# A two-layer graph attention network with routed experts: edge counting and edge lists moved under the first stage, attention terms stored in parts, smaller first batches

## The chip, the cores and the metric

The program runs on one core of one Trainium2 chip (the chip has eight). The metric is device time in microseconds (us); the result compares medians of several runs taken on the same chip.

## What is computed

The reference takes 10000 nodes with 512 features and 20000 directed edges (5000 random pairs in both directions and one loop per node), sorted by destination. A second set of loops is added inside. Cut to what matters:

```
def gat_conv(x, src, dst, W, att_src, att_dst, bias):
    h = (x @ W).reshape(N, HEADS, HID)              # 4 heads of 256
    a_src = sum(h * att_src, -1); a_dst = sum(h * att_dst, -1)
    e = leaky_relu(a_src[src] + a_dst[dst], 0.2)
    alpha = softmax of e over the edges of each dst
    return segment_sum(alpha[:, :, None] * h[src], dst) + bias
h = relu(gat_conv(layernorm(x), W1, ...))            # 512 -> 1024
h = relu(gat_conv(h, W2, ...))                       # 1024 -> 1024
x = x + h @ fcW + fcb
x = x + ffn(layernorm(x))                            # 8 experts, Sinkhorn gates, top 1250 tokens each
```

## The kernel before

All products are split in a high and a low part (three matmuls for one). Nodes are worked in 79 tiles of 128. Each engine has its own program, written out by hand; they meet at semaphores and, between the stages, at the counter `phase`, which every engine raises and then waits for.

**First stage** (`all_steps`, L87; one step per tile). SyncE (SP) loads a tile of x and stores the tile of h = layernorm(x) @ W1 that is done (`step`, L587). VectorE (DVE) normalises (`normalise`, L1487), copies a third of h and the eight attention terms of the tile into the table `att[0]` (L1520, L1521), makes the low part `xT_lo` (L1511), makes one-hot tests of two columns of the edge table (`one_hots`, L1474, six instructions) and takes the statistics of the next tile (L1470). TensorE (PE) does 4 transposes, 2 counting products of those one-hots (`counts`, L1120) and 36 products (L1142 to L1144) per tile. The 158 columns of edges are so counted over all 79 steps: how many loops and how many other edges each node has. Beside this GpSimd (POOL) scatters the 158 columns of edges into the DRAM table `packed`, sorted by node (`scatter`, L740: two copies L746 and L747, then an indirect DMA L750, at most four of them in flight), and then prepares W2 and fcW (L766 to L788: load, split, attention products).

**Between the stages.** After step 79 PE sums the counts over a tile, DVE builds `table` (where each tile's edges begin in `packed`; L1534 to L1561), and SP writes the whole of `att[0]`, 79 tiles of 128 rows of 36 bytes, to DRAM (`att_rows`, L592). When that has landed, the next stage begins.

**First layer** (`gat_layer(0)`; steps -6 to 81, one per tile). `BATCHES` (L46) groups tiles: 2, 2, 3, then 8 each, 12 groups in all. For a group SP reads per tile the start from `table` and loads the list of its edges from `packed` in two DMAs (`lists`, L601, L608 to L610); DVE makes indices from it (`index`, L1593); POOL fetches the attention terms of the sources and destinations of each tile by four indirect DMAs (`att_of`, L811; all of POOL's fetches have line L807); DVE and PE turn them into softmax shares in four stages (`pack_terms` L1613, `shift_terms`, `find_shares`, `keep_shares`; on PE `turn_terms` L1254, `turn_counts`, `turn_shares`), which `stage_of` (L516) places at steps: for the first group -6 to -3, for the second all four at -1, for the third 0, 0, 1, 1, for the others 6 to 3 steps ahead of their first tile. Per tile POOL then gathers rows of h (`rows_of`, L825: `near_h`, `near_q`), ACT and DVE weigh them, PE sums them by node (L1238 to L1247), DVE adds the node's own row (`gathered`), PE transposes (L1204), ACT and DVE split (L999, L1764), and PE multiplies by W2 (L1179 to L1181). POOL's order at the start is: attention of tiles 0 and 1, rows of tiles 0 and 1, attention of tiles 2 to 6, then per step -2, -1, 0 attention of 3, 3, 2 tiles and one tile's rows, from step 1 one tile of each. At the end `att_rows[1]` is stored whole (L697), and its landing opens the second layer.

**Second layer** (`gat_layer(1)`). The same with fcW in place of W2, with the residual, a layernorm (its power is done by POOL, `power`, L834) and the gate's product; the lists and indices are those of the first layer, the groups are the same. Then routing and experts, which the diff does not touch.

Columns of edges are counted two per step:

```
for u in range(2):
    j, slot = bass.ds(2 * t.n + u, 1), 2 * t.s + u
    dve.tensor_scalar(hot_lo[:, slot, :], iota[:], e_lo[:, j], None, ALU.is_equal)
    dve.tensor_scalar(hot_hi[:, slot, 0:TT], iota[:, 0:TT], e_hi[:, j], e_self[:, j], ALU.is_equal, ALU.mult)
    dve.tensor_scalar(hot_hi[:, slot, TT:2 * TT], iota[:, 0:TT], e_hi[:, j], e_other[:, j], ALU.is_equal, ALU.mult)
```

Of the kernel before, what the change touches and what calls it, by code (L numbers as in the profile page):

```python
# [13 lines left out]
P = 128  # L14
# [9 lines left out]
TT = 84  # L24
# [21 lines left out]
BATCHES = [(0, 2), (2, 2), (4, 3)] + [(t, 8) for t in range(7, NT, 8)]  # L46
# [40 lines left out]
def all_steps(body, before, after=0, tiles=NT):  # L87
    for i in range(-before, tiles + after):
        body(lambda d, i=i: Tile(i // 2, i % 2 + d) if 0 <= i + d < tiles else None)


def gnn_ffn_kernel(nc, x, src, dst, W1, att_src1, att_dst1, b1, W2, att_src2, att_dst2, b2, fcW, fcb,
                   gate_w, experts, out):
    ctx = ExitStack()
    with ctx:
# [44 lines left out]
        fc_lo = sbw("fc_lo", [P, KH * D], F32R)  # L140

# [16 lines left out]
        e_hi = sbe("e_hi", [P, EC])  # L158
        e_lo = sbe("e_lo", [P, EC])
# [9 lines left out]
        pos_col = sbe("pos_col", [P, 4, 1], I32)  # L169
        row_col = sbe("row_col", [P, 4, 2], I32)  # L170
        hot_lo = sbe("hot_lo", [P, 4, P], BF16)
        hot_hi = sbe("hot_hi", [P, 4, 2 * TT], BF16)
# [33 lines left out]
        col_copied = sem("col_copied")  # L206
# [24 lines left out]
        ix = sbg("ix", [P, 2, NT, 2], I32)  # L231
        at_tile = sbg("at_tile", [P, 2, NT])
        off_tile = sbg("off_tile", [P, 2, NT])
        off_half = sbg("off_half", [P, NT])
        drop = sbg("drop", [P, 2, NT])
        src_ok = sbg("src_ok", [P, 2, NT, 1], I32)
        dst_ok = sbg("dst_ok", [P, 2, NT, 1], I32)
        src_half = sbg("src_half", [P, NT, 1], I32)
        half_int = sbg("half_int", [P, 1], I32)
        half_no = sbg("half_no", [P, 1])  # L240
# [23 lines left out]
        at_wide = sbg("at_wide", [P, NT])  # L264
        half_step = sbg("half_step", [P, 1])
# [49 lines left out]
        ix_got = [sem("ix_got0"), sem("ix_got1")]  # L315
        index_ready = sem("index_ready")
# [63 lines left out]
        m_gated = sem("m_gated")  # L380
        gat.close()
# [125 lines left out]

        def tiles_in_slot(n, b):
# [27 lines left out]
        def overfull(eng, n, body):  # L536
# [11 lines left out]
            with eng.If(full > 0):  # L548
                with eng.Fori(0, NT - 1) as t:
                    tile(t, P)  # L550
                tile(NT - 1, LAST)

        @block.sync
        def _(sp):
# [16 lines left out]

            def store_h1(t):
# [23 lines left out]
            sp.wait_ge(att_stored, 16)  # L596
# [3 lines left out]
            def gat_layer(n):  # L600
                def lists(b):  # L601
                    if n == 1 or not 0 <= b < len(BATCHES):
                        return
                    if b >= 2:
                        sp.wait_ge(index_ready, b - 1)
                    a, m = BATCHES[b]
                    for t in range(a, a + m):
                        first = sp.value_load(table[0:1, 0, t:t + 1], min_val=0, max_val=E)  # L608
                        sp.dma_start(ix[:, 0, t, :], packed[bass.ds(first, C0), :]).then_inc(ix_got[b % 2], 16)
                        sp.dma_start(ix[:, 1, t, :], packed[bass.ds(first + C0, C1), :].rearrange("(o r) w -> o r w", o=1).to_broadcast((HEADS, C1, 2))).then_inc(ix_got[b % 2], 16)  # L610

# [1540 lines left out]
```

## Time and profile before

| | us |
|---|---|
| median of 3 runs (3346.18 to 3351.24) | 3348.87 |
| the profiled execution | 3353.46 |
| its span, first to last instruction | 3351.7 |
| busy: PE, DVE, POOL, ACT | 2839.5 (85%), 2346.9 (70%), 1605.2 (48%), 917.8 (27%) |
| mean granted TensorE clock (1.00 is 2.4 GHz, 0.50 is 1.2 GHz) | 0.924 |

The stages follow each other in time, so the share of an engine over the whole span says little; the table of stretches gives busy time and granted clock for each stage. In a timeline or a chain a row has the start and the length in us; the bracket behind it is how long the engine had stood idle and what ended that. PEld is the weight load of TensorE, SPq, DVEq and POOLq the sequencers of the engines. A stage is limited by what its engines wait for in that stage.

### The profile page before, as it was taken

The page shows a single profiled execution, that of the slowest core. Times are in us where ns is not written, and L with a number is a line of the kernel's source. Part 1 is how long each engine was busy: PE and PEld are TensorE (multiplying, and loading weights), DVE is VectorE, ACT ScalarE, POOL GpSimd, SP SyncE. Part 2 cuts the span into 40 slices and gives each one's busy share as a digit, 9 for nine tenths or more (in the row PEclk, how much of TensorE's full clock was granted, in tenths as well). Part 3 has the DMA queues.
Part 4 walks back from the last instruction along what each step waited for, and adds up shares of the span by engine and source line. Part 5 has one row for each costly group of instructions (what it writes and reads, how often), then busy time and mean ns, then how long its engine had stood idle before and what let it go on. Part 6 is the DMA issues. An engine that isn't in the chain of part 4 may idle for free.

```text
span 3351.7 us, 51546 instructions
## 1 busy us (share of the span) xinstructions
PE 2839.5 (85%) x16913; PEld 2554.1 (76%) x16915; DVE 2346.9 (70%) x6269; ACT 917.8 (27%) x1787; POOL 1605.2 (48%) x1934
## 2 busy tenths in 40 slices
PE   3999988069999999999999259999999999126998
PEld 3999988059999999999999147777777777115777
DVE  6777887266766676676665368787888886687663
ACT  1222211012222222222221024444444443201333
POOL 5665676463344434444210566665655521004776
PEclk9999999579999999999999579999999999557999
DMA  3333334523344443443332535555555553204888
GB/s 108 124 127 130 122 125 142 46 75 109 105 114 119 116 115 97 118 114 111 119 115 65 55 102 166 165 167 167 162 160 173 156 171 122 101 0 84 142 143 136
DMA packets 219841, 401.06 MB, mean 120 GB/s; under 512 B 95634, under 2 KB 95886, under 8 KB 219576
## 3 DMA queue, kind: packets, MB, share of 16 engines
q1 hardware_dynamic: 139176, 262.47, 25.9%
q0 software_dynamic: 80400, 135.28, 17.9%
q8 instruction: 139, 2.28, 0.3%
q14 instruction: 126, 1.03, 0.1%
HBM read 291.24 MB, written 145.82 MB: 130 GB/s over the span
## 4 chain that ended last, share of the span: by engine, by line
PE 63%; DVE 16%; POOL 5%; issue 5%; DVEq 4%; DMA 4%; SPq 2%; ACT 1%; POOLq 0%; ACTq 0%
PE ps L1179 10%; PE ps L1181 9%; PE ps L1180 9%; PE ps L1190 4%; PE ps L1204 3%; PE ps L1191 3%; PE ps L1192 3%; PE ps L1142 3%; PE ps L1143 3%; PE ps L1144 3%; PE ps L1238 2%; PE ps L1240 2%; PE ps L1239 2%; POOL out_dram L926 2%; DMA att_rows<-att 1%
## 5 line engine op out<-in xcount | busy, mean ns | idle before, releaser
L1179 PE MATMUL ps<-w_hi,act_hi 128*128 128x344 f32 x1896 | 623.5, 329 | 0.0
L1180 PE MATMUL ps<-w_lo,act_hi 128*128 128x344 f32 x1896 | 607.0, 320 | 0.0
L1181 PE MATMUL ps<-w_hi,act_lo 128*128 128x344 f32 x1896 | 606.4, 320 | 0.0
L807 POOL DMA_INDIRECT near_h<-h_rows,src_ok x158 | 160.9, 1018 | 601.8 <-DVEq L1727 569.9
L807 POOL DMA_INDIRECT src_att<-att_rows,src_ok x316 | 308.2, 975 | 205.6 <-issue 95.4
L985 ACT ACTIVATE msg_hi<-near_h,alpha_t 128x256 fp32r<-128x256 f32 x632 | 269.9, 497 | 462.6 <-PE ps L1247 404.8
L1179 PEld LDWEIGHTS ps<-w_hi,act_hi 128*128 128x128 f32 x1896 | 357.8, 189 | 2.7
L1181 PEld LDWEIGHTS ps<-w_hi,act_lo 128*128 128x128 f32 x1896 | 357.5, 189 | 0.0
L1180 PEld LDWEIGHTS ps<-w_lo,act_hi 128*128 128x128 f32 x1896 | 357.4, 188 | 0.0
L807 POOL DMA_INDIRECT dst_att<-att_rows,dst_ok x316 | 314.0, 994 | 88.6 <-issue 88.6
L999 ACT ACTIVATE act_hi<-ps 128x1024 fp32r<-128x1024 f32 x158 | 162.0, 1025 | 675.9 <-PE ps L1204 675.9
L1142 PE MATMUL ps<-w_hi,xT_hi 128*128 128x344 f32 x948 | 311.2, 328 | 0.0
L1143 PE MATMUL ps<-w_lo,xT_hi 128*128 128x344 f32 x948 | 306.3, 323 | 0.0
L1144 PE MATMUL ps<-w_hi,xT_lo 128*128 128x344 f32 x948 | 304.9, 322 | 0.0
L1764 DVE SCALAR_TENSOR_TENSOR act_lo<-ps,act_hi 128x1024 fp32r<-128x1024 f32 x158 | 193.5, 1225 | 141.7 <-ACT act_hi L999 132.7
L1721 DVE SCALAR_TENSOR_TENSOR msg_lo<-near_h,alpha_t,msg_hi 128x256 fp32r<-128x256 f32 x632 | 263.0, 478 | 21.1 <-ACT msg_hi L985 20.4
L1190 PE MATMUL ps<-fc_hi,act_hi 128*128 128x512 f32 x632 | 277.3, 439 | 0.0
L1752 DVE SCALAR_TENSOR_TENSOR gathered<-own,own_share,ps 128x256 f32<-128x256 f32 x632 | 261.7, 476 | 15.0
L1191 PE MATMUL ps<-fc_lo,act_hi 128*128 128x512 f32 x632 | 260.5, 412 | 0.0
L1192 PE MATMUL ps<-fc_hi,act_lo 128*128 128x512 f32 x632 | 259.5, 411 | 0.0
L750 POOL DMA_INDIRECT packed<-row_col,pos_col x158 | 160.1, 1013 | 136.0 <-POOL row_col L747 131.2
L1777 DVE TENSOR_TENSOR result<-ps,bias_row 128x344 f32<-128x344 f32 (+1 forms) x237 | 121.0, 510 | 117.1 <-PE ps L1181 114.4
(363 smaller groups left out, 6190.2 us busy)
## 6 DMA issues: line engine op xcount, KB each, us to landing
own<-h_rows SPq DMA_DIRECT2D x158, 512.0 KB, 4.2
h_rows<-h_out SPq DMA_DIRECT2D x79, 512.0 KB, 2.9
h_rows<-result SPq DMA_DIRECT2D x79, 512.0 KB, 5.3
x_in<-in_x_dram SPq DMA_DIRECT2D x78, 256.0 KB
x_plus<-in_x_dram SPq DMA_DIRECT2D x78, 256.0 KB, 3.8
out_dram<-result SPq DMA_DIRECT2D x78, 256.0 KB, 3.1
xn_rows<-result SPq DMA_DIRECT2D x78, 256.0 KB, 3.8
ew_raw<-in_L_ffn_experts_dram SPq DMA_DIRECT2D x8, 1024.0 KB, 12.8
```

Of the source, the lines that this page charges most:

```text
L807: pool.indirect_dma_start(out=to, out_offset=None, in_=rows_of, in_offset=bass.IndirectOffsetOnAxis(ap=index, axis=0), bounds_check=end, o ...
L985: done = act.activation(msg_hi[:, c], near_h[:, g % 2, c], ACT.Copy, scale=alpha_t[:, s, j * HEADS + m:j * HEADS + m + 1])
L1142: pe.matmul(cols, xT_hi[:, t.s, a], w1_hi[:, k, w], start=(k == 0), stop=False)
L1143: pe.matmul(cols, xT_hi[:, t.s, a], w1_lo[:, k, w], start=False, stop=False)
L1144: mm = pe.matmul(cols, xT_lo[:, t.s, a], w1_hi[:, k, w], start=False, stop=(k == KD - 1))
L1179: pe.matmul(cols, act_hi[:, g % 2, a], w2_hi[:, k, w], start=(k == 0), stop=False)
L1180: pe.matmul(cols, act_hi[:, g % 2, a], w2_lo[:, k, w], start=False, stop=False)
L1181: mm = pe.matmul(cols, act_lo[:, g % 2, a], w2_hi[:, k, w], start=False, stop=(k == KH - 1))
L1190: pe.matmul(bank(0), act_hi[:, g % 2, a], fc_hi[:, w], start=False, stop=False)
L1191: pe.matmul(bank(0), act_hi[:, g % 2, a], fc_lo[:, w], start=False, stop=False)
L1192: mm = pe.matmul(bank(0), act_lo[:, g % 2, a], fc_hi[:, w], start=False, stop=(k == KH - 1))
L1721: dve.scalar_tensor_tensor(msg_lo[:, c], near_h[:, g % 2, c], alpha_t[:, s, j * HEADS + m:j * HEADS + m + 1], msg_hi[:, c].bitcast(F32), A ...
```

## The change

Four columns of edges are counted per step, so that counting ends with step 39; the test of loop or other edge is folded into a code (`e_code`), so a column takes two vector instructions, not three. Totals and `table` are made in steps 40 to 42. The scatter is unrolled, with its copies gone (the DMA takes its columns from the edge table itself). SP begins the lists at step 44, one tile per step, for 32 tiles, after it has waited for the whole scatter; the rest follow in the first layer, two tiles per step. `att_rows` is stored in six parts, each when its tiles are done, in both layers. The groups are 2, 2, 3, 3, 4, 5, 7, then 8 (14 in all); the second group's four stages lie at -4 to -1. POOL fetches the attention of tiles 0 to 3 first, then clears three buffers (first layer only), then rows of tiles 0 and 1, then per step three tiles of attention and one of rows until it is 14 tiles ahead.

```diff
-BATCHES = [(0, 2), (2, 2), (4, 3)] + [(t, 8) for t in range(7, NT, 8)]
+BATCHES = [(0, 2), (2, 2), (4, 3), (7, 3), (10, 4), (14, 5), (19, 7)] + [(t, min(8, NT - t)) for t in range(26, NT, 8)]
+LISTS = [(t, min(8, NT - t)) for t in range(0, NT, 8)]
+PER_STEP = 4
+COUNT_STEPS = (EC + PER_STEP - 1) // PER_STEP
+LIST_STEP = COUNT_STEPS + 4
+LISTED = 32
+ATT_STORES = [[(50, 0, 24), (54, 24, 48), (62, 48, 60), (70, 60, 68), (77, 68, 75), (NT + 1, 75, NT)],
+              [(24, 0, 23), (48, 23, 46), (66, 46, 64), (74, 64, 72), (78, 72, 76), (NT + 1, 76, NT)]]
...
-            if b == 0:
-                return (-6, -5, -4, -3)[stage]
-            if b == 1:
-                return -1
-            if b == 2:
-                return (0, 0, 1, 1)[stage]
+            if b < 3:
+                return ((-6, -5, -4, -3), (-4, -3, -2, -1), (-1, 0, 1, 1))[b][stage]
...
-            def step(s):
+            def step(s, i):
                 store_h1(s(-1))
                 load_x(s(4))
+                for part, (when, _, last) in enumerate(ATT_STORES[0]):
+                    if when == i:
+                        if part == 0:
+                            sp.wait_ge(parts_ready, 2)
+                        sp.wait_ge(h1_right, last)
+                        att_store(0, part)
+                if i == LIST_STEP:
+                    for m in range(4):
+                        sp.wait_ge(scattered[m], 16 * ((EC + 3 - m) // 4))
+                    sp.wait_ge(table_ready, 1)
+                if 0 <= i - LIST_STEP < LISTED:
+                    list_of(i - LIST_STEP)
             all_steps(step, 4, 1)
-            sp.wait_ge(parts_ready, 2)
-            sp.dma_start(att_rows[0].rearrange("(t p) a -> p t a", p=P), att[0][:, 0:NT, :]).then_inc(att_stored, 16)
+            sp.wait_ge(h1_right, NT)
+            att_store(0, len(ATT_STORES[0]) - 1)
...
                     store(i - 1)
+                    for t in (LISTED + 2 * i, LISTED + 2 * i + 1):
+                        if n == 0 and LISTED <= t < NT:
+                            list_of(t)
+                    for part, (when, _, last) in enumerate(ATT_STORES[1]):
+                        if n == 0 and when == i:
+                            att_store(1, part)
...
-            def scatter(k, c, wait):
-
-                slot = c % 4
-                if wait is not None:
-                    pool.wait_ge(scattered[slot], wait)
-                    pool.sem_inc(passed, 1)
-                pool.tensor_copy(pos_col[:, slot, :], e_pos[:, bass.ds(2 * k + c, 1)]).then_inc(col_copied, 1)
-                pool.tensor_copy(row_col[:, slot, :], e_row[:, bass.ds(2 * k + c, 1), :].rearrange("p o w -> p (o w)")).then_inc(col_copied, 1)
-                pool.wait_ge(col_copied, 2 * (2 * k + c) + 2)
...
+            for c in range(EC):
+                if c >= 4:
+                    pool.wait_ge(scattered[c % 4], 16 * (c // 4))
+                pool.indirect_dma_start(out=packed, out_offset=bass.IndirectOffsetOnAxis(ap=e_pos[:, c:c + 1], axis=0),
+                                        in_=e_row[:, c, :], in_offset=None, bounds_check=packed_end, oob_is_err=False).then_inc(scattered[c % 4], 16)
...
-                for t in range(2):
+                for t in range(4):
                     att_of(t, src_ok, src_att)
                     att_of(t, dst_ok, dst_att)
+                if n == 0:
+                    pool.memset(near_h[:], 0.0)
+                    pool.memset(near_q[:], 0.0)
+                    pool.memset(x_plus[:], 0.0)
+                    pool.drain()
                 rows_of(0)
                 rows_of(1)
...
+                done = 4
                 for i in range(-2, NT + 1):
+                    upto = min(i + 14, 3 * i + 12) + 1
+                    if upto - done > 1:
                         power(i - 1)
...
-                for u in range(2):
-                    j, slot = bass.ds(2 * t.n + u, 1), 2 * t.s + u
...
+                for u in range(columns_of(t.n)):
+                    j, slot = PER_STEP * t.n + u, PER_STEP * t.s + u
+                    dve.tensor_scalar(hot_lo[:, slot, :], iota[:], e_lo[:, j:j + 1], None, ALU.is_equal)
+                    dve.tensor_scalar(hot_hi[:, slot, :], iota_code[:], e_code[:, j:j + 1], None, ALU.is_equal)
...
+                if i == COUNT_STEPS:
+                    count_nodes()
+                if i == COUNT_STEPS + 2:
+                    count_tiles()
+                for k, (a, m) in enumerate(LISTS):
+                    if a + m <= LISTED and LIST_STEP + a + m + 1 == i:
+                        index(k)
...
+                    for k, (a, m) in enumerate(LISTS):
+                        if n == 0 and a >= LISTED and (a + m - 1 - LISTED) // 2 + 2 == i:
+                            index(k)
```

`count_nodes`, `count_tiles` and `index` hold the instructions that stood behind the first stage and in the first layer (L1534 to L1561, L1593), with five small ones for the half of a partition added; `list_of` is the body of `lists` for one tile.

## Rows read from the trace of the kernel before

**Rows 1.** Stretches by stage: us, busy of PE, PEld, DVE, ACT, POOL (instructions), clock, DMA share, GB/s.

```profile
53.50:382.20 328.70, 328.19 (x2187) 326.58 (x2185) 252.65 (x883) 81.87 (x206) 195.83 (x429) 1.00 0.38 126
382.20:583.20 201.00, 178.76 (x1127) 171.08 (x1125) 167.05 (x436) 39.15 (x105) 140.38 (x175) 0.97 0.39 129
583.20:693.10 109.90, 14.17 (x54) 9.33 (x53) 39.18 (x162) 9.05 (x18) 46.44 (x53) 0.52 0.43 45
693.10:756.70 63.60, 49.82 (x286) 46.57 (x285) 38.11 (x105) 11.42 (x23) 43.95 (x44) 0.89 0.32 90
...
1843.90:1923.00 79.10, 13.19 (x52) 8.49 (x52) 25.87 (x91) 6.97 (x15) 40.02 (x41) 0.55 0.53 53
```

**Rows 2.** DVE's groups of instructions, 60 to 375 us: busy, mean ns | idle before.

```profile
L1511 DVE TENSOR_TENSOR xT_lo<-ps,xT_hi 128x512 fp32r<-128x512 f32 x50 | 34.6, 692 | 25.1 <-ACT xT_hi L954 24.7
...
L1494 DVE SCALAR_TENSOR_TENSOR ln_step<-ln_mv,ln_rstd 128x1 f32<-128x1 f32 x50 | 8.1, 162 | 4.4 <-issue 0.4
```

**Rows 3.** The same view, 382 to 583 us.

```profile
L1494 DVE SCALAR_TENSOR_TENSOR ln_step<-ln_mv,ln_rstd 128x1 f32<-128x1 f32 x25 | 26.2, 1048 | 2.0
...
L1482 DVE TENSOR_SCALAR hot_lo<-iota,e_lo 128x128 bf16<-128x128 f32 x52 | 16.5, 317 | 0.0
```

**Rows 4.** DVE's timeline: the first one-hot of a step and what follows the last.

```profile
206.97 0.28 DVE L1482 TENSOR_SCALAR hot_lo<-iota,e_lo 128x128 bf16<-128x128 f32 x1
...
208.58 0.69 DVE L1470 BATCH_NORM_STATS2 ln_stats<-x_in 128x6 f32<-128x512 f32 x1
```

**Rows 5.** All that touches the table packed: durations in ns, first and last start; landing.

```profile
L750 POOL DMA_INDIRECT packed<-row_col,pos_col x158: 982/987/1774, 13.0 to 363.0; - x158
...
DMA to landing us min/median/max: 6.2/6.4/6.5
```

**Rows 6.** POOL's timeline: the last instruction of its weight preparation.

```profile
583.04 0.32 POOL L788 TENSOR_TENSOR w_lo<-wa_f,w_hi 128x64 fp32r<-128x64 f32 x1 [0.15 <-issue]
```

**Rows 7.** DVE's timeline behind the first stage: first and last of counts and table.

```profile
583.92 0.25 DVE L1534 TENSOR_SCALAR self_count<-ps 128x84 f32<-128x84 f32 x1
...
588.51 0.25 DVE L1561 TENSOR_SCALAR table<-table,full_scan 1x84 int32<-1x84 int32 x1
```

**Rows 8.** The chain of waits: start, us, what it is.

```profile
584.81 23.33 DMA att_rows<-att
...
697.58 4.01 DMA near_q<-h_rows,src_half
...
1848.43 22.05 DMA att_rows<-att
```

**Rows 9.** POOL's timeline at the start of the first layer.

```profile
608.29 1.80 POOL L791 MEMSET near_h<- 128x2048 f32 x1 [24.93 <-SPq L597]
...
618.01 1.11 POOL L807 DMA_INDIRECT src_att<-att_rows,src_ok  x1 [4.94 <-DVEq L1611]
...
623.24 1.01 POOL L807 DMA_INDIRECT src_att<-att_rows,src_ok  x1 [0.31 <-issue]
...
680.52 1.01 POOL L807 DMA_INDIRECT src_att<-att_rows,src_ok  x1 [21.35 <-DVEq L1634]
```

**Rows 10.** DVE's timeline there: first group packed, its shares kept, the wait for lists.

```profile
632.54 0.17 DVE L1625 TENSOR_TENSOR edge_terms<-src_att,dst_att 128x16 f32<-128x16 f32 x1 [1.67 <-DMA dst_att<-att_rows,dst_ok]
...
645.17 0.17 DVE L1694 COPY alpha_t<-ps 128x8 f32<-128x8 f32 x1
...
669.23 0.18 DVE L1600 TENSOR_TENSOR at_tile<-ix,tile_base 128x16 f32<-128x16 f32 x1 [16.80 <-DMA ix<-packed]
```

**Rows 11.** The chain of waits in the second layer: rows of tile 2.

```profile
1927.38 1.01 POOL near_h L807
```

**Rows 12.** Stretches of layer 1, then 2: plain steps, then steps with a group (columns as rows 1).

```profile
800.00:842.40 42.40, 42.40 (x268) 41.16 (x268) 26.43 (x57) 10.61 (x21) 17.76 (x19) 1.00 0.39 110
856.50:901.00 44.50, 44.50 (x281) 42.21 (x281) 33.47 (x82) 11.07 (x22) 17.52 (x19) 1.00 0.41 109
2016.50:2057.10 40.60, 40.60 (x217) 33.34 (x216) 33.15 (x92) 19.32 (x37) 25.84 (x27) 1.00 0.55 166
2057.10:2107.50 50.40, 45.86 (x230) 36.51 (x229) 41.25 (x124) 19.82 (x38) 28.24 (x30) 0.93 0.52 160
```

More of the change, by code:

```diff
@@ L88, in all_steps @@
     for i in range(-before, tiles + after):
-        body(lambda d, i=i: Tile(i // 2, i % 2 + d) if 0 <= i + d < tiles else None)
+        body(lambda d, i=i: Tile(i // 2, i % 2 + d) if 0 <= i + d < tiles else None, i)
 def gnn_ffn_kernel(nc, x, src, dst, W1, att_src1, att_dst1, b1, W2, att_src2, att_dst2, b2, fcW, fcb,
@@ L534, in backwards, with overfull @@
             return a[:, ::-1]
-        def overfull(eng, n, body):
+        def overfull(eng, n, body, after=None):
             full = eng.value_load(table[0:1, 4, TT - 1:TT], min_val=0, max_val=NT)
@@ L551, in overfull @@
                 tile(NT - 1, LAST)
+                if after is not None:
+                    after()
         @block.sync
@@ L570, in _, with att_store, list_of @@
                 sp.dma_start(att_vec[:, m, :], a.rearrange("(o h) c -> o (h c)", o=1).to_broadcast((P, H))).then_inc(att_in[1], 16)
+            def att_store(n, part):
+                _, a, b = ATT_STORES[n][part]
+                sp.dma_start(att_rows[n][a * P:b * P, :].rearrange("(t p) a -> p t a", p=P), att[n][:, a:b, :]).then_inc(att_stored, 16)
+            def list_of(t):
+                k = t // 8
+                if t % 8 == 0 and k >= 2:
+                    sp.wait_ge(index_ready, k - 1)
+                first = sp.value_load(table[0:1, 0, t:t + 1], min_val=0, max_val=E)
+                sp.dma_start(ix[:, 0, t, :], packed[bass.ds(first, C0), :]).then_inc(ix_got[k % 2], 16)
+                sp.dma_start(ix[:, 1, t, :], packed[bass.ds(first + C0, C1), :].rearrange("(o r) w -> o r w", o=1).to_broadcast((HEADS, C1, 2))).then_inc(ix_got[k % 2], 16)
             def store_h1(t):
@@ L600, in gat_layer @@
             def gat_layer(n):
[L601 to L610, printed above, removed]
                 def own_rows(t):
@@ L673, in gat_layer @@
                     sp.dma_start(gate_cols[:], gate_w[0].rearrange("(k p) e -> p k e", p=P)).then_inc(small_in, 16)
-                    for b in range(2):
-                        lists(b)
                     for m in range(2):
                         sp.dma_start(bias_row[:, m, :], (b1, b2)[m].rearrange("(o n) -> o n", o=1).to_broadcast((P, H))).then_inc(bias_in, 16)
-                    lists(2)
                 for t in range(2):
@@ L681, in gat_layer @@
                 for i in range(-2, NT + 2):
-                    for b in range(3, len(BATCHES)):
-                        if BATCHES[b][0] - 20 == i or (i == -2 and BATCHES[b][0] - 20 < i):
-                            lists(b)
                     x_rows(i + 1)
@@ L790, in _ @@
             pool.wait_ge(phase, 5)
-            pool.memset(near_h[:], 0.0)
-            pool.memset(near_q[:], 0.0)
             pool.memset(src_att[:], 0.0)
@@ L1522, in right, with count_nodes @@
                 dve.drain().then_inc(h1_right, 1)
-            def step(s):
+            def count_nodes():
+                dve.wait_ge(parts_summed, 2)
+                dve.tensor_scalar(self_count[:], bank(7)[:, 0:TT], 1.0, None, ALU.add)
+                dve.tensor_copy(other_count[:], bank(7)[:, TT:2 * TT])
+                dve.drain()
+                for n in range(2):
+                    dve.tensor_copy(att[n][:, :, 2 * HEADS], self_count[:])
+                dve.drain().then_inc(parts_ready, 1)
@@ L1525, in step @@
+            def step(s, i):
                 normalise(s(2))
@@ L1896, in gat_layer @@
                 if n == 0:
-                    for b in range(3):
-                        index(b)
                     dve.wait_ge(bias_in, 32)
@@ L1914, in gat_layer @@
                         (pack_terms, shift_terms, find_shares, keep_shares)[stage](b)
-                    for b in range(3, len(BATCHES)):
-                        if max(BATCHES[b][0] - 18, -2) == i:
-                            index(b)
+                    for k, (a, m) in enumerate(LISTS):
+                        if n == 0 and a >= LISTED and (a + m - 1 - LISTED) // 2 + 2 == i:
+                            index(k)
                 overfull(dve, n, overfull_tile)
```

219 lines of the change are left out of this document (102 added, 117 removed).

## The prediction

> **What bounds the kernel now.** I read the stretches by stage first, then the chain of waits at the two seams, then DVE and POOL inside them. In the first stage PE is never idle up to 382 us; a tile is 42 matmuls (36 products, 4 transposes, 2 counts), so the stretch holds 2187/42 = 52.1 tiles at 6.31 us. From 382 us on, when POOL prepares W2, a tile costs 201.0/(1127/42) = 7.49 us, 1.18 more [rows 1]. Then come 110 us with PE busy for 14 and the clock granted at 0.52, nearly always the lower level of 1.2 GHz, and a start-up of 63.6 us for three tiles [rows 1] that take 42.4 once the layer runs full [rows 12]. There is a second such hole of 79 us before layer 2 [rows 1]. In the holes no engine is the limit: one store of the attention table takes 23.33 and 22.05 us [rows 8], POOL and DVE wait 21.35 and 16.80 us for lists [rows 9, 10]. What shortens them shortens the kernel; the full stretches of layer 1 (PE busy 42.40 of 42.40 us [rows 12]) can only grow.
>
> **First stage.** The 158 counting products only move, from two to four a step, so PE alone would need 79 x 6.31 = 498.5 us, from 53.5 to 552. The rest is what DVE can't hide.
> Before 382 us DVE waits 24.7 us in 50 steps for xT_hi, 0.49 a step [rows 2]: its own chain is 6.31 - 0.49 = 5.8 us. Six one-hot instructions take 208.58 - 206.97 = 1.61 us [rows 4]. Eight would take 2.15 at the same price, 0.54 more, against the 0.49 spare and the two further matmuls of PE's step; below, two-thirds of the instructions per column at a wider tile give no gain I would count. Taken: 0.4, hidden, in steps 0 to 39; with POOL's preparation beside it, not.
> That preparation blocks DVE by 7.49 - 5.8 = 1.7 us a step, and the block lies in the layernorm chain, not in the one-hots: L1494 goes from 162 to 1048 ns, hot_lo stands at 317 [rows 2, 3]. From step 40 on the one-hots are gone: 5.8 - 1.6 + 1.7 = 5.9 us, under PE's 6.2. So the 1.18 us a tile disappear as soon as counting is over.
> When does the preparation run? It takes from the last scatter at 363.0 [rows 5] to 583.3 [rows 6], 220 us. The scatter goes at (363.0 - 13.0)/157 = 2.23 us now. Without the copies it is held by four in flight and a landing of 6.4 us [rows 5], 1.6 us each, or by its issue of 0.99 plus the 0.3 that POOL leaves between fetches [rows 9]; bounds 1.3 and 2.23, taken 1.65: end at 274 + 6. Preparation then lies at 280 to 500, steps 35 to 68. Five of these steps still count: 5 x (5.8 + 0.4 + 1.7 - 6.5) = 7 us. Counts and table take 4.8 us on DVE [rows 7], index blocks and five added instructions some 6 more by the same prices per instruction, in steps with 0.3 us to spare; of 0 to 11 us I take 6. The five store parts put up to 24/79 of 23.33 us = 7 us of DMA work ahead of an x load on SP's queue; x is loaded a step early, so between 0 and 10, taken 3. SP's two list DMAs and table read per tile come after the step's own load and store, which they do not hold up while SP has time left. The stage ends at 552 + 16 = 568, not 583.2: **-15 us**. The preparation, which ends with the stage now, will end long before it.
> The wait added at step 44 stands before SP's stores of h and loads of x; with the scatter done at 280 and step 44 at 54 + 44 x 6.3 + 7 = 338, it costs nothing.
>
> **First seam.** Stage end to phase was 608.1 - 583.2 = 24.9 us. The last part has 4 of 79 tiles, 1.2 us of 23.33, beside the landing of the last h store: I take 5 (3 to 8). **-20 us**. By the Trainium skill, page "DMA: Bandwidth & Descriptors", section "Anatomy of one DMA", a DMA has about 2 us of fixed cost whatever its size, which speaks against splitting a store: by it the last part takes 2 us more than by its rows, and the seam would be 2 us longer; no row here has a store this small.
>
> **Start of layer 1.** Count from the phase (608.2 before). Tile 0's products began at +84.9, tile 3's at +148.5 [rows 1]. Now POOL starts its fetches at about +2 (lists and indices are there; before +9.8 [rows 9]), four tiles of four fetches at (623.24 - 618.01) = 5.23 each end at +23. Clearing near_h, near_q and x_plus moves behind them, 3.6 us by the 1.80 of near_h [rows 9] and sizes of 2048, 1024 and 1024 elements; rows of tiles 0 and 1 go out at +27 to +32, near_q of tile 0 lands 4.0 us later [rows 8], at +32. A group's shares take 645.17 - 632.54 = 12.6 us [rows 10]; group 0's fetches are in at +16, so its shares at +29 are not last. From shares and rows to the first product it took 693.1 - 645.2 = 47.9 us, of which 16.8 was the list wait [rows 10] and 12.6 group 1's chain, squeezed into step -1 and now spread over -4 to -1. That leaves 18.5: first product at +51 (bounds: +47 and +64, if group 1's chain stays exposed). The next three tiles took 63.6; group 2 no longer has to be packed inside step 0, but its last two stages and the packing of group 3 still sit in step 1. Between 42.4 and 63.6 I take 55. What is late next is POOL: at 3 x 5.23 + 2.6 = 18.3 us a step, rows of tiles 2 to 5 go out at +50, +68, +87 and +105, each some 10 us ahead of the sums that want them. Tile 3 at +106: **-42 us**.
> Two more groups: 44.5 - 42.4 = 2.1 us of PE transposes each [rows 12], **+4 us**. SP's lists, two tiles a step, and DVE's six index blocks lie under PE in layer 1 as nine did before.
>
> **Second seam.** 22.05 us of store become a part of 3 tiles in 79 beside the last h store, about 1 us: **-21 us** (18 to 22).
>
> **Layer 2.** Rows of tile 2 go out at 1927.38, 56.6 us after the seam ended at 1870.8 [rows 8, 11]. In the new order 7 tiles of attention and two pairs of rows stand ahead, 7 x 5.23 + 2 x 2.6 = 42 us, so the start gains some 15. But a group costs 50.4 - 40.6 = 9.8 us here, where DVE is the longer chain and the clock falls to 0.93 [rows 12]; that price hardly depends on the group's size, since its instructions run over edges in the free dimension. Two more groups: 19.6, less what they share with the start-up. Taken: **+2 us** (-15 to +10).
>
> Sum: -15 - 20 - 42 + 4 - 21 + 2 = -92 us. Against the profiled execution's 3353.46 that is 3261; the median of the runs lies 4.6 lower, so the forecast is 3256.
>
> **Rivals.**
> A. The vector engine's blocks don't shrink with its work: the preparation slows 220/7.49 = 29 tiles by 1.18 each, 34 us, and the 11 of table and indices come on top, 45 in place of 16. For it: DVE and POOL then meet at other instants than now. Against: the blocks lie in the layernorm chain and the slack behind them grows by 1.6. 3285.
> B. Nothing leaks (-9), and the extra groups of layer 2 hide in its start-up (-17): 3230. For it: PE is idle there anyway. Against: the groups of tiles 14 and 19 lie in steps 8 to 16, when the layer runs full.
> C. Slower than before. Without the copies the scatters come closer together, and if their landing grows with that, SP's wait at step 44 stops x loads and h stores, hence PE, and the preparation starts late. With scatters done at X, the seam is at about X + 225 (220 of preparation, 5 of seam) instead of 573. It eats all 92 us when X = 440, a pace of 2.7 us, a landing of 10.8. At twice today's landing, X = 519, 171 us more: 3427. Against: 158 landings lie between 6.2 and 6.5 [rows 5], with three in flight already.
> D. Every scatter is issued as slowly as the slowest now, 1774 ns, 0.79 more than the median [rows 5]: pace 2.4, X = 392, seam at 617, 44 later: 3300. Some scatters meet such a delay already, most don't. The Trainium skill, page "SBUF — State Buffer", section "SBUF: two separate sides", says that a DMA issued from POOL cannot have its descriptors written while DVE holds the shared port pair in a two-port mode; by that rule the time would be this rival's, and the median of 987 ns bears it out for few scatters only.
>
> **Numbers.** Forecast 62% (its own range 3238 to 3274), A 13%, B 16%, C 4%, D 5%. A measurement of this kernel can tell about 0.2% (7 us) from no change; only C, beyond its point, is not faster: faster 0.95, same 0.01, slower 0.04. The range 3226 to 3290 holds A, B and the forecast with its bounds, and leaves out C, D and what little of A lies above.
>
> **What would show it.** The last scatter should start near 274, counting end near 315, the stage near 568, with a tile at 6.2 to 6.5 us while POOL prepares W2; the two stores at the seams should be gone from the chain; tile 3 of layer 1 should begin some 106 us after the seam, with no wait for ix. In layer 2 there should be two more groups of 9.8 us each and an earlier start. If SP waits at step 44, or POOL's preparation ends the stage, C or D is right; if tiles stay at 7.5 after step 40, A.

## The result and the profile after

The changed kernel takes 3303.69 us (median of 4 runs, 3298.86 to 3311.58) against 3350.05 for the kernel before: ratio 0.9857, interval 0.9843 to 0.9872, 46 us less. The forecast was 94 less: the sign was right, the size half, and the time lies above the range. All times below are of the profiled executions (3298.86 us here, span 3297.1) unless a median or a ratio is named.

First the stretches, cut at the changed kernel's own stage ends, with the columns of [rows 1]. The first stage stands in four parts: counting alone; counting beside GpSimd's preparation of W2; the table; the rest. Then come the first seam with the start of layer 1, its first three tiles, and the second seam.

```profile
53.50:234.20 180.70, 180.70 (x1230) 179.85 (x1229) 143.34 (x534) 44.18 (x112) 130.34 (x133) 1.00 0.39 124
234.20:338.50 104.30, 83.04 (x482) 79.69 (x481) 93.14 (x203) 15.87 (x43) 76.05 (x102) 0.87 0.32 104
338.50:403.00 64.50, 55.15 (x348) 54.50 (x347) 55.91 (x115) 13.73 (x36) 47.16 (x62) 0.92 0.38 123
403.00:596.10 193.10, 192.19 (x1258) 191.12 (x1256) 112.25 (x364) 47.76 (x121) 17.64 (x15) 1.00 0.49 138
596.10:653.90 57.80, 13.63 (x51) 8.90 (x51) 30.73 (x103) 8.94 (x18) 39.78 (x43) 0.55 0.28 79
653.90:709.40 55.50, 48.56 (x287) 45.86 (x286) 37.51 (x103) 11.54 (x23) 42.42 (x43) 0.91 0.32 84
1799.80:1854.00 54.20, 14.32 (x51) 9.30 (x51) 26.95 (x94) 7.38 (x17) 36.68 (x38) 0.53 0.27 80
```

Read against [rows 1]: the hole ahead of layer 1 went from 109.9 to 57.8 us, its first three tiles from 63.6 to 55.5, the hole ahead of layer 2 from 79.1 to 54.2. That is what was forecast. But the first stage ends at 596.1, not at 583.2 as before and not at 568 as forecast. The loss is in the second and third line. A counting step has 44 matmuls, so 104.3 us hold 11 steps of 9.5 us; alone, a step takes 180.70/(1230/44) = 6.46 by this count.

More views say what meets there. First all that touches `packed`, to hold against [rows 5]:

```profile
L773 POOL DMA_INDIRECT packed<-e_row,e_pos x158: 966/970/1107, 13.0 to 215.9; - x158
...
DMA to landing us min/median/max: 6.2/6.3/6.4
```

The scatter now ends at 216; a pace of (215.9 - 13.0)/157 = 1.29 us, which is the issue of 0.97 and 0.3 between two. The landing line is not a scatter's, here or in [rows 5]. It tells of those DMAs of the view whose landing was found, and these are the two stores that fill `packed` ahead of the scatter; in the kernel before, each by its own line:

```profile
L733 POOL DMA_DIRECT2D packed<-nowhere x1: 787/787/787, 4.7 to 4.7; - x1
...
DMA to landing us min/median/max: 6.5/6.5/6.5
...
L734 POOL DMA_DIRECT2D packed<-nowhere x1: 604/604/604, 5.4 to 5.4; - x1
...
DMA to landing us min/median/max: 6.2/6.2/6.2
```

A scatter lands sooner. The fifth waits for the first, and so on, so four paces of 1.29 leave a landing 5.2 us at most; the semaphore counts in the trace come about 2.1 us after the start of the issue in most scatters, 4.9 in the slowest that has them all. The waits for one come to 1.8 us in all 158. So the landing held next to nothing, and the preparation starts at 220 (POOL's timeline) and meets the counting steps; it ends at 439.5:

```profile
220.35 0.59 POOL L784 DMA_DIRECT2D stage<-in_L_gnn_W_dram  x1 [3.45 <-DMA packed<-e_row,e_pos]
...
439.21 0.32 POOL L803 TENSOR_TENSOR w_lo<-wa_f,w_hi 128x64 fp32r<-128x64 f32 x1 [0.15 <-issue]
```

DVE's one-hot groups, 60 to 215 us (alone) and then 225 to 350 us (beside the preparation; L1513 is a small instruction of the layernorm chain):

```profile
L1498 DVE TENSOR_SCALAR hot_lo<-iota,e_lo 128x128 bf16<-128x128 f32 x96 | 29.5, 308 | 0.0
L1499 DVE TENSOR_SCALAR hot_hi<-iota_code,e_code 128x168 bf16<-128x168 f32 x96 | 29.2, 305 | 0.0
...
L1499 DVE TENSOR_SCALAR hot_hi<-iota_code,e_code 128x168 bf16<-128x168 f32 x47 | 33.3, 708 | 0.0
L1498 DVE TENSOR_SCALAR hot_lo<-iota,e_lo 128x128 bf16<-128x128 f32 x46 | 16.0, 347 | 0.0
...
L1513 DVE TENSOR_SCALAR ln_step<-ln_step 128x1 f32<-128x1 f32 x14 | 2.2, 154 | 1.1
```

In [rows 3] the one-hots stood untouched beside the preparation; here hot_hi more than doubles. Two timelines of the changed kernel, DVE and then POOL, show one such meeting, and one in the table:

```profile
334.93 2.48 DVE L1499 TENSOR_SCALAR hot_hi<-iota_code,e_code 128x168 bf16<-128x168 f32 x1
...
364.18 2.44 DVE L1554 TENSOR_SCALAR full_f<-tile_sum 1x84 f32<-1x84 f32 x1
...
334.88 2.42 POOL L800 TENSOR_TENSOR w_lo<-stage,w_hi 128x1024 fp32r<-128x1024 f32 x1 [0.21 <-issue]
...
364.17 2.39 POOL L788 TENSOR_TENSOR prod<-stage,att_vec 128x1024 f32<-128x1024 f32 x1
```

A test of 1 x 84 numbers takes 2.44 us because it began just behind a POOL instruction of 2.39, and lasts until that one ends. The Trainium skill, page "SBUF — State Buffer", section "SBUF: two separate sides", has the rule for this: some of VectorE's instructions share a pair of ports with GpSimd's, which one instruction holds to its end while the other stands. The trace agrees: DVE's ends at 366.62, POOL's at 366.56.

### The profile page after: what moved, and what is told of

Its sections match the earlier page's. It is cut to its first block, busy times and chain, and to the rows that moved or that the text cites. A ratio compares the mean times of both kernels' runs of the same rounds, so it can differ in the third digit from the quotient of the medians.

```text
span 3297.1 us, 50456 instructions
## 1 busy us (share of the span) xinstructions
PE 2853.2 (87%) x16962; PEld 2567.4 (78%) x16963; DVE 2353.6 (71%) x6224; ACT 920.7 (28%) x1791; POOL 1550.1 (47%) x1619
## 4 chain that ended last, share of the span: by engine, by line
PE 52%; issue 14%; DVE 13%; POOL 13%; POOLq 3%; DVEq 3%; DMA 2%; ACT 0%; SPq 0%; ACTq 0%
PE ps L1194 10%; PE ps L1196 9%; PE ps L1195 9%; POOL packed L773 4%; PE ps L1219 3%; PE ps L1205 3%; PE ps L1206 3%; PE ps L1207 3%; POOLq L793 3%; PE ps L1253 2%; PE ps L1255 2%; PE ps L1254 2%; POOL src_att L818 1%; POOL out_dram L940 1%; POOL x_tok L928 1%
## 5 line engine op out<-in xcount | busy, mean ns | idle before, releaser
L1779 DVE SCALAR_TENSOR_TENSOR gathered<-own,own_share,ps 128x256 f32<-128x256 f32 x632 | 261.6, 476 | 16.2 <-issue 1.4
L849 POOL TENSOR_TENSOR ln<-ln,half_neg 128x1 f32<-128x1 f32 x79 | 57.3, 725 | 288.5 <-DVE ln L1822 288.5
```

## The experiments

The theory after this reading: the loss is the overlap of the preparation with counting and table, not the counting itself. Rivals: each tile pays whatever it counts; the new one-hot form is at fault; the slow steps have another cause. A step's length below is the distance between the first products of two tiles. Unhindered, 40 counting steps at 6.43 and 39 others at 6.10, as they run where the preparation is away, end the stage at 53.5 + 495.1 = 548.6; a kernel's excess is its stage end less that. The changed kernel's is 47.5.

**Preparation after the table.**

```diff
             pool.wait_ge(att_in[1], 32)
+            pool.wait_ge(table_ready, 1)
```

> The changed kernel with one wait more: GpSimd starts the preparation of W2 only when the table is built (step 42). Theory (the preparation beside the counting steps and the table costs 34 + 11 us of the first stage): steps 28 to 38 fall from 9.5 to 6.43 us, no step of 15 us, the last product tile starts near 544 instead of 590; the preparation runs from about 330 to 550 without slowing the steps (6.1 to 6.2 us), the stage ends near 550, layer 1's phase comes near 555 instead of 601; about 3258 us. Rival 1 (the vector engine's blocks cost a tile 1.2 us whether it counts or not): 29 steps at 7.3, a gain of 12 us only, 3292. Rival 2 (the slow steps have nothing to do with the preparation): steps 28 to 38 stay at 9.5 and the time at 3304. Rival 3: the preparation now ends last, phase at 560 to 570, 3263 to 3273.

Measured: 3267.08 us, ratio 0.9726 (0.9694 to 0.9757), where the change had 0.9857. Its stretches, the second and last part of the first stage, then DVE's one-hots from 225 to 312 us and POOL's last preparing instruction:

```profile
235.00:338.50 103.50, 103.50 (x701) 103.07 (x700) 77.53 (x281) 25.62 (x65) 3.99 (x3) 1.00 0.38 128
...
403.00:560.60 157.60, 147.75 (x956) 144.97 (x956) 116.59 (x276) 35.45 (x93) 100.03 (x120) 1.00 0.53 150
...
L1500 DVE TENSOR_SCALAR hot_hi<-iota_code,e_code 128x168 bf16<-128x168 f32 x46 | 13.9, 303 | 0.0
L1499 DVE TENSOR_SCALAR hot_lo<-iota,e_lo 128x128 bf16<-128x128 f32 x46 | 12.9, 281 | 0.0
...
561.38 0.32 POOL L804 TENSOR_TENSOR w_lo<-wa_f,w_hi 128x64 fp32r<-128x64 f32 x1 [0.15 <-issue]
```

Every counting step is 6.43 again, and 103.5 us hold 701 matmuls, where 104.3 held 482. That settles the cause of the slow counting steps, and rival 2 falls. The stage ends at 560.6, excess 12.0, ten more than expected: 2.7 in one step behind an index block, 8 in steps 68 to 74. So "the rest is free once counting is over" was only nearly true, but rival 1's 1.2 us a tile is refuted too: most of these steps take 6.1. The preparation ends a microsecond behind the stage, so rival 3 names the right hour (the phase comes near 566) but not the cause: in the last kernels below the preparation ends 25 to 26 us ahead of the stage, and the phase still comes 5 us behind the stage.

The pair of stretches also splits the price. At 103.50/701 = 0.148 us a matmul, 482 are 71.2 us; beside the preparation PE was busy 83.0 at a granted clock of 0.87, and idle 21.3. Of the 33 us lost in the 11 steps 21 were waiting and 12 were products run, after such waits, partly at the lower level.

**Preparation after the counts**, the same line with `parts_summed` in place of `table_ready`, so that the table is built beside the preparation.

```diff
+            pool.wait_ge(parts_summed, 2)
```

> As the kernel with the preparation after the table, but it starts as soon as the last count is summed (step 40), so that the table at step 42 is built beside it. Theory: the counting steps are as fast as there (6.43), but the table's step is again some 9 us too long (15.1 in the changed kernel), so the stage ends near 559 and the time is 9 to 11 us above the other, about 3268; 34 us of the loss are the counting steps', 11 the table's. Rival: the table's step costs no more than its instructions alone (about 5 us hidden by the slack): same time as the other.

Measured: 3274.23 us, ratio 0.9759 (0.9725 to 0.9794). The stage ends at 571.7, 11.1 later than with the wait for the table, as expected; the shape is another. No step reaches 15 us; the longest is 9.7, and steps 43 to 60 take 7.3 in the mean. What they show is a rhythm, and it is the one of the kernel before. Six of its rows, a layernorm instruction in DVE's timeline, tile after tile:

```profile
415.48 0.65 DVE L1494 SCALAR_TENSOR_TENSOR ln_step<-ln_mv,ln_rstd 128x1 f32<-128x1 f32 x1
421.76 1.71 DVE L1494 SCALAR_TENSOR_TENSOR ln_step<-ln_mv,ln_rstd 128x1 f32<-128x1 f32 x1
430.44 0.81 DVE L1494 SCALAR_TENSOR_TENSOR ln_step<-ln_mv,ln_rstd 128x1 f32<-128x1 f32 x1
438.15 0.66 DVE L1494 SCALAR_TENSOR_TENSOR ln_step<-ln_mv,ln_rstd 128x1 f32<-128x1 f32 x1
444.44 1.65 DVE L1494 SCALAR_TENSOR_TENSOR ln_step<-ln_mv,ln_rstd 128x1 f32<-128x1 f32 x1
453.07 0.57 DVE L1494 SCALAR_TENSOR_TENSOR ln_step<-ln_mv,ln_rstd 128x1 f32<-128x1 f32 x1
```

The delays repeat every third tile, and 444.44 - 421.76 = 22.7 us, the length of one piece of W2. Three tiles fitted one piece, so the same instructions met each time, and 7.49 us a tile was a third of a piece. The mean of 1048 ns [rows 3] was a property of that rhythm, not of the instruction.

**Preparation where the prediction had it.**

```diff
+            pool.wait_ge(hot_used, 35)
```

> The changed kernel, with the preparation held until the 35th counting step's products are done, near 280 us, where the prediction had put its start (it was 220). It tells the number of overlapped counting steps from the price of one. If the price was right at 1.4 us and only the number wrong, the last four or five counting steps exceed 6.43 by 6 to 7 us in all, and the stage ends near 565. If a step costs 3.1 as it did in the changed kernel, they exceed it by 10 to 16, the table beside the preparation costs about 11 again, what leaks later 5 to 10: stage end 575 to 585, time about 3280. Rival (the rhythm of the two engines falls otherwise at another start): no excess in the counting steps, and the loss in steps 43 to 60, as where it began after the counts: stage end near 571.

Measured: 3280.24 us, ratio 0.9789 (0.9774 to 0.9804). The preparation starts at 274.9, and the stage ends at 578.7. POOL's first preparing instruction, then stretches from the first late step on:

```profile
274.90 0.59 POOL L785 DMA_DIRECT2D stage<-in_L_gnn_W_dram  x1 [57.35 <-PE ps L1140]
...
292.00:311.00 19.00, 15.74 (x97) 15.20 (x96) 16.88 (x38) 2.95 (x8) 13.49 (x17) 0.91 0.40 134
311.00:348.00 37.00, 31.21 (x204) 30.39 (x202) 31.89 (x73) 7.73 (x20) 28.31 (x40) 1.00 0.31 100
348.00:440.00 92.00, 83.19 (x516) 81.47 (x517) 79.26 (x158) 19.64 (x52) 64.45 (x85) 0.94 0.51 143
```

Only two counting steps are late, 10.05 and 8.82 us: 6.0 in all, 3.0 each. The forecast had 7 for the five beside the preparation; that sum was near, though no step cost its 1.4. The table costs 9.7 in two steps where 6 was forecast for table and indices, and some 12 leak behind it where the forecast had nothing. So even with the start that was forecast the stage ends 10.7 us later than the forecast's 568; the changed kernel's 596.1 is another 17.4, the price of starting 55 us earlier.

**The two one-hots of a column in the other order.**

```diff
-                    dve.tensor_scalar(hot_lo[:, slot, :], iota[:], e_lo[:, j:j + 1], None, ALU.is_equal)
                     dve.tensor_scalar(hot_hi[:, slot, :], iota_code[:], e_code[:, j:j + 1], None, ALU.is_equal)
+                    dve.tensor_scalar(hot_lo[:, slot, :], iota[:], e_lo[:, j:j + 1], None, ALU.is_equal)
```

> The changed kernel with the two one-hot tests of a column in the other order (hot_hi first, then hot_lo). In the counting steps beside the preparation hot_hi took 708 ns in the mean instead of 305, hot_lo 347 instead of 308. If the block goes by the form or the width (168 columns against 128), hot_hi stays near 700 and hot_lo near 350. If it goes by the place (the second of a pair meets GpSimd's request), hot_lo rises to about 700 and hot_hi falls to about 350. Time near 3304 either way, within 10 us.

Measured: 3303.97 us in its one run. DVE's groups, 225 to 340 us:

```profile
L1499 DVE TENSOR_SCALAR hot_lo<-iota,e_lo 128x128 bf16<-128x128 f32 x50 | 33.4, 669 | 0.0
L1498 DVE TENSOR_SCALAR hot_hi<-iota_code,e_code 128x168 bf16<-128x168 f32 x50 | 20.1, 402 | 0.0
```

The block goes with the place, not with the form: now the narrow test, second of its pair, is the one that stands. The new form is not at fault. By place in the step it is the second and the eighth of the eight tests that stand: 1.06 and 0.88 us in the mean in the changed kernel (the other six 0.32 to 0.50), 0.99 and 0.75 here (the others 0.30 to 0.47). Why these two are hit stays open.

**`att_rows` stored whole** at both seams.

```diff
-ATT_STORES = [[(50, 0, 24), (54, 24, 48), (62, 48, 60), (70, 60, 68), (77, 68, 75), (NT + 1, 75, NT)],
-              [(24, 0, 23), (48, 23, 46), (66, 46, 64), (74, 64, 72), (78, 72, 76), (NT + 1, 76, NT)]]
+ATT_STORES = [[(NT + 1, 0, NT)],
+              [(NT + 1, 0, NT)]]
...
+            sp.wait_ge(parts_ready, 2)
             att_store(0, len(ATT_STORES[0]) - 1)
```

> The changed kernel with att_rows stored whole at both seams, as before, all else as changed. Theory (the store's length is the seam): the first seam grows from 5.1 to 24.9 us (a store of 23.3 us in place of a part), the second by 22.05 less the 4.4 of the last part, 17.7: together +37, ratio to the changed kernel about 1.011. Rival 1: the five parts had slowed the first stage by taking SP's queue, so 3 to 7 us come back and the sum is +31 to +34. Rival 2 (the seams are held by something else, the preparation or the lists): under +10.

Measured: 3336.74 us, ratio 0.9957 (0.9944 to 0.997), 1.0101 of the changed kernel's, which is 33 us with some 7 either way. POOL's first instruction of the phase, in the changed kernel and here, then the last store ahead of layer 2 in the chain of waits, again of both:

```profile
601.21 0.34 POOL L806 MEMSET src_att<- 128x288 f32 x1 [161.68 <-SPq L633]
...
1799.98 4.38 DMA att_rows<-att
```

```profile
622.17 0.34 POOL L807 MEMSET src_att<- 128x288 f32 x1 [183.74 <-SPq L634]
...
1821.49 23.40 DMA att_rows<-att
```

With stage ends at 596.1 and 597.6 the first seam is 5.1 against 24.6 us; the second store is 4.4 against 23.4. Together 38.5, the expected 37. Rival 1's 31 to 34 lies within the times as well, but its cause doesn't show: the stage ends 1.5 us later without the five early parts, not 3 to 7 earlier.

**The old groups** (2, 2, 3, then eights), all else as changed.

```diff
-BATCHES = [(0, 2), (2, 2), (4, 3), (7, 3), (10, 4), (14, 5), (19, 7)] + [(t, min(8, NT - t)) for t in range(26, NT, 8)]
+BATCHES = [(0, 2), (2, 2), (4, 3)] + [(t, 8) for t in range(7, NT, 8)]
```

> The changed kernel with the twelve groups of before (2, 2, 3, then eights), all else as changed. Theory (a group has a price of its own: 2.1 us in layer 1, 9.8 in layer 2): layer 1 some 4 us shorter in its full stretch, layer 2 some 20 shorter, while the eight tiles of the fourth group need their attention by step 1, which costs each layer 5 to 10 us at its start: 3285 to 3295. Rival (the small groups pay at the start): both starts lose 20 us or more, the time is 3305 or above.

Measured: 3281.98 us, ratio 0.9776 (0.9745 to 0.9807): faster than with the change's own groups. Three stretches, first of the changed kernel, then of this one: three tiles at the start of layer 1, the rest of it, layer 2.

```profile
653.90:709.40 55.50, 48.56 (x287) 45.86 (x286) 37.51 (x103) 11.54 (x23) 42.42 (x43) 0.91 0.32 84
709.40:1799.80 1090.40, 1089.56 (x6865) 1049.34 (x6864) 748.42 (x1804) 267.53 (x529) 394.33 (x398) 1.00 0.40 110
1854.00:2783.90 929.90, 851.96 (x4359) 686.85 (x4358) 742.54 (x2164) 379.26 (x706) 493.58 (x515) 0.95 0.50 154
```

```profile
654.30:718.00 63.70, 50.23 (x286) 47.29 (x285) 37.56 (x102) 11.42 (x23) 48.83 (x49) 0.86 0.32 83
718.00:1804.50 1086.50, 1085.70 (x6841) 1047.53 (x6841) 734.46 (x1740) 266.66 (x527) 385.60 (x392) 1.00 0.40 110
1858.40:2771.50 913.10, 842.82 (x4335) 681.52 (x4334) 726.98 (x2099) 378.37 (x705) 494.64 (x516) 0.96 0.50 157
```

The small groups save 8.2 us at the start of layer 1 and cost 3.9 in its full stretch and 16.8 in layer 2: 12.5 lost. The profiled executions differ by 17.9; the rest of that lies behind layer 2, in the routing, which took 507 to 522 us in the profiled runs of kernels that do not differ there.

**Attention fetched later**, and **one power moved forward**, both against a wait of DVE in layer 2, which the changed kernel's timeline shows:

```profile
1886.37 0.22 DVE L1825 SCALAR_TENSOR_TENSOR ln<-ln 128x1 f32<-128x1 f32 x1 [9.59 <-POOL ln L849]
```

```diff
-                    upto = min(i + 14, 3 * i + 12) + 1
+                    upto = (6, 9, 10, 11, 12, 13, 15, 16, 17, 18, 20, 21, 23, 24)[i + 2] + 1 if i < 12 else min(i + 14, 3 * i + 12) + 1
```

> The changed kernel, but GpSimd fetches one tile of attention a step from step 0 to 3, then two in some steps, until it is 14 ahead again at step 12 (before: three a step from step -2 on, 14 ahead from step 2). Theory (in layer 2 the vector engine waits 9.6 us for GpSimd's power of tile 0, which stands behind three tiles of attention and a pair of rows): that wait goes, the step of 31.6 us in layer 2 falls to about 20, layer 2's first four steps (79 us) by 10 to 16; layer 1, which has no power, gains 0 to 5: about 3290. Rival 1: the attention of tiles 10 to 25 now arrives too late for its groups, the steps 4 to 14 grow by as much: 3300 or above. Rival 2: the rows, not the power, hold the step: under 4 us of gain.

Measured: 3300.39 us, ratio 0.9843 (0.9828 to 0.9858), not to be told from the change. Layer 2's first four steps fall from 78.8 to 65.3 us, as expected, but by its end the layer is only 4 us shorter: the steps of tiles 9 and 10 grow to 16.2 and 15.4. The gain was real and was given back, as rival 1 said.

```diff
-                    if upto - done > 1:
+                    if upto - done > 1 and i != 1:
                         power(i - 1)
...
                         att_of(t, dst_ok, dst_att)
+                        if i == 0 and t == done:
+                            power(0)
```

> The fastest kernel so far (preparation after the table, loaded one piece ahead, twelve groups), with one instruction of GpSimd moved: in layer 2 the power of tile 0 stands behind the first of step 0's three tiles of attention, not behind all three and a pair of rows. There the vector engine waits 9.6 us for it, from 1843.8 to 1853.4, while the value it works on is there at 1834. Theory: that wait ends at about 1841, the step of 36 us falls to about 27, layer 2 gains 5 to 9 us: ratio near 0.9655. Rival: the rows of tile 2, not the power, hold the next product, or the group of tiles 7 to 14 waits for its attention in turn: under 2 us, ratio 0.968.

Measured: ratio 0.9701 (0.9679 to 0.9723), no gain on the kernel it started from (below). POOL's power, then DVE's timeline:

```profile
1839.53 0.60 POOL L855 TENSOR_TENSOR ln<-ln,half_neg 128x1 f32<-128x1 f32 x1
...
1864.47 0.23 DVE L1660 TENSOR_TENSOR edge_terms<-src_att,dst_att 128x64 f32<-128x64 f32 x1 [14.01 <-DMA dst_att<-att_rows,dst_ok]
```

The power comes 13 us earlier and the wait for it is gone, but DVE now waits 14.0 us for the attention of tiles 7 to 14. In both trials what was late at this start was something in POOL's row of fetches, whatever stood first in it.

**Together.** The fastest kernel has the wait for the table, the old groups, and each piece of W2 loaded while the one before it is worked on:

```diff
-                pool.dma_start(staged(n, w), piece_of(w, k)).then_inc(late_in[n % 2], 16)
+                if n == 0:
+                    pool.dma_start(staged(n, w), piece_of(w, k)).then_inc(late_in[n % 2], 16)
+                if n + 1 < len(pieces):
+                    pool.drain()
+                    w_next, _, _, k_next = pieces[n + 1]
+                    pool.dma_start(staged(n + 1, w_next), piece_of(w_next, k_next)).then_inc(late_in[(n + 1) % 2], 16)
```

> The changed kernel with three edits: the preparation starts after the table, each piece of W2 is loaded while the one before it is worked on, and the groups are the twelve of before. The wait alone gave 3267 (phase 566, where the preparation's end at 561.7 had come last), the old groups alone 3282. Theory: a piece takes 19 us in place of 22.4 to 27, the preparation ends near 505, the stage near 553, phase near 558, 8 us earlier than with the wait alone; the old groups take 17 to 22 us off as they did alone; about 3235, ratio to before near 0.964. Rival 1: the denser preparation blocks the vector engine more, the steps after 43 grow to 7 us, stage end 570: 3248 or above. Rival 2: a step falls into step with a third of a piece (7.5 us was a third of 22.5): 19/3 = 6.3, a loss of 6 us only over 27 steps, stage end 556: 3240.

Measured: 3240.6 us, ratio 0.9679 (0.9666 to 0.9693), 113 us under the kernel before in the same round (3354.05), where the change was 46. The preparation ends at 534, the stage at 559.3 in place of 560.6: loading ahead brought 1 us, and the rest of the gain is, by difference, the groups'. That the preparation's end had come last in the first of these kernels, as the expectation says, was misread: the stage's had.

> The changed kernel with the preparation after the table, its pieces loaded one ahead, and the later attention fetches; the groups stay the fourteen of the change. Theory: phase near 558 instead of 601 (43 us), and the 10 to 16 us of the later fetches: 3240 to 3250. Rivals as for the parts: with the fetches of no use, 3258; with the denser preparation blocking more, 3260 or above.

Measured: 3265.04 us, ratio 0.9737 (0.9722 to 0.9752), the same as with the wait for the table alone: loading ahead and the later fetches bring nothing together either.

## Why the prediction was half right

Of the 48 us between 3256 and 3303.69, ten lie in which execution was profiled: the one before was 4.6 above the median, the changed one 4.8 below. The other 38, between 3261 and 3298.86, are 28 in the first stage, 2 at the start of layer 1, 5 from the end of layer 1 to the end of layer 2, and 4 in the routing, which the forecast left as it was; layer 1's full stretch gave 1 back.

- **The seams** (-20 and -21) were right in size: 24.9 became 5.1 us, and from layer 1's end to the landing of the last part it is 4.6 us (1799.8 to 1804.4) where it was 26.6. Storing whole again gave 38.5 back. By their rows alone the last parts would have taken 1.2 and 0.8 us; they took 3.6 (597.48 to 601.05) and 4.4. The fixed cost of about 2 us that the prediction cites from the Trainium skill, page "DMA: Bandwidth & Descriptors", section "Anatomy of one DMA", stands there for DMAs issued by GpSimd; for these of SP it points the right way and is too small. The -21 came all the same, because the store before went out 4.5 us after layer 1's end (1843.9, then 1848.43 [rows 1, 8]) and now goes out 0.2 after it: a gain that is not in the forecast's sum.
- **The start of layer 1** (first product at the phase +51, tile 3 at +106) came at 601.2 + 52.7 and + 108.2.
- **Two more groups** (+4 in layer 1, 9.8 each in layer 2) cost 3.9, and 8.4 each. Layer 2, from its first product at 1923.0 [rows 1] to its end at 2842.2, grew from 919.2 to 929.9. Counted from the seam's end, as the +2 was, it grew by 8, within its -15 to +10: from there to the first product only 2.6 us were gained, and of the 15 that the start was to gain a good part went into the wait for POOL's power and fetches.
- **The first stage** (-15) failed: it was 13 longer, and 28 later than forecast. Three steps of it failed. First the scatter's pace, "taken 1.65": it came from four in flight over a landing of 6.4 us, but that landing is the two fills' and not a scatter's, so the only bound was the issue, 1.3, which stood beside it and is what came (1.29). The preparation began at 220, not at 280, and eleven counting steps were late, not five; held to where the forecast had it, the stage ends 17.4 us earlier. Second "the block lies in the layernorm chain, not in the one-hots", read from a mean over one rhythm: beside eight one-hots the meetings fell elsewhere, a late step cost 3.1, not 1.4, and the clock took a third of that. Third what was put at nothing or too low behind the counts. "So the 1.18 us a tile disappear as soon as counting is over" left out some 12 us in the kernel with the forecast's own start, and table and indices (6) cost 9.7 there, 11 in the changed kernel. These two are why that kernel still misses 568, by 10.7 us, though its counting steps came in at 6.0 against 7, the 3 for the stores did not show, and the unhindered stage ends at 548.6, not at 552.
- **Rivals.** A has the right total by luck: its 34 + 11 = 45 put the stage's end at 552 + 45 = 597, against 596.1, and its reason, that DVE and POOL then meet at other instants, is what happened. But the 34 came from eleven counting steps at 3.1, not from 29 tiles at 1.18. In the kernel that prepares after the table most of those tiles run at 6.1 beside it, and the sign named for A, tiles that stay at 7.5 after step 40, is missing in the changed kernel: from step 49 on, with 26 us of preparation left, it runs at 6.1. Losses of 12 to 23 us in all do remain in the kernels that prepare after the counts or the table. B is refuted: the stage lost 47.5 us, and the two groups cost 16.8 in layer 2. C and D are refuted by the scatter's last start at 216, not at 390 or later, by its slowest issue, 1107 ns, and by SP's wait at step 44, which met a finished scatter. The "158 landings between 6.2 and 6.5" held against C are the misread line. D's 3300 lies nearest to the measured time, by luck alone. The rule of the Trainium skill beside D, from the section named above, that VectorE can keep GpSimd from writing a DMA's descriptors, shows in no issue of a scatter of this run (966 to 1107 ns).

The change sped up the scatter, and the faster scatter pulled the preparation onto the steps that had no slack left. The rival that was missing is exactly that: work that comes free earlier, and what it then collides with. That a locked rhythm would have kept the one-hots free in the changed kernel as well was not tried; it is read from rows alone.

## What to carry to other kernels

Before a bound is built on a line of a view, see which instructions the line counts: a landing of two fills passed here for that of 158 scatters. Ask of every part that gets faster what it releases, and put that work where the other engine has slack: one wait on a semaphore brought nearly as much here as the whole change. A mean delay taken while two engines run in step holds for that step only; when one side's period changes, bound it by the longest instruction of the other, here 2.4 us a meeting. A group or a split has a price in every stage that uses it: the small groups helped layer 1's start and cost layer 2 twice as much.

## What the runs showed of the hardware

Beside GpSimd's preparation the delays fell on some of VectorE's instructions that take their inputs from SBUF (the one-hots, x_norm, the layernorm's products, tests of 1 x 84), up to 2.5 us each. The copy from PSUM (497 ns) and the product with an operand in PSUM (692) kept their times beside it. So did, with inputs in SBUF, the statistics (693), their aggregate (182), the reciprocal (164) and one small layernorm instruction (L1513, 154): an input in SBUF alone does not make an instruction wait. Indirect DMAs issued one after another on POOL came every 1.29 us, with four in flight. And a waiting PE pays twice: at a granted clock of 0.87 in the mean, 482 matmuls took 83.0 us where they take 71.2 at full clock.
